# How far GpSimd may gather ahead of TensorE's transposes, and where the transposes of a tile stand

## The edit

The ring gets 14 buffers. In tile 0 GpSimd may still be 8 rows in front of the transposes, in tiles 1 to 3 it may be 12. In tiles 2 and 3 TensorE transposed quads 3 and 4 one behind the other, and quads 5 and 6 likewise; now layer-1 matmuls stand between them, and in tile 3 quad 6 comes behind feature 12. ScalarE's and VectorE's orders of `split_e(t, 6)`, `relu_h1` and `copy_h1T` follow. `LEAD0` and `LEAD` are counts of rows. The number of transposes, matmuls and gathers is the same.

```diff
--- before.py
+++ after.py
@@ -16,7 +16,9 @@
     NT = B // P
     QF = 4
     NQ = -(-F // QF)
-    RING = 8
+    RING = 14
+
+    LEAD0, LEAD = 8, 12
     SPG = 4
     ROWS = P // SPG
     NG = P // SPG
@@ -235,8 +237,9 @@
                     pool.wait_ge(ids_loaded, 16)
                 for f in quad_features(q):
                     n = t * F + f
-                    if n >= RING:
-                        old_t, old_f = divmod(n - RING, F)
+                    lead = LEAD if t else LEAD0
+                    if n >= lead:
+                        old_t, old_f = divmod(n - lead, F)
                         pool.wait_ge(transposed, old_t * (F + 1) + old_f + 1)
                     nc.gpsimd.indirect_dma_start(
                         rows[:, n % RING, :], None, tables[f],
@@ -362,13 +365,13 @@
                     split_wp()
                 split_e(t, 4)
                 split_e(t, 5)
-                if t >= 2:
+                relu_h1(u)
+                if t < NT - 1:
                     split_e(t, 6)
-                relu_h1(u)
-                if t == 1:
+                    copy_h1T(u)
+                else:
                     split_e(t, 6)
-                copy_h1T(u)
-                if t == NT - 1:
+                    copy_h1T(u)
                     relu_h2(u)
             u = NT - 1
             sums(u, 0, 2)
@@ -505,9 +508,12 @@
                     split_wp()
                 split_e(t, 4)
                 split_e(t, 5)
-                split_e(t, 6)
-                copy_h1T(u)
-                if t == NT - 1:
+                if t < NT - 1:
+                    split_e(t, 6)
+                    copy_h1T(u)
+                else:
+                    copy_h1T(u)
+                    split_e(t, 6)
                     relu_h2(u)
             u = NT - 1
             sums(u, 0, 2)
@@ -727,29 +733,28 @@
                 if u >= 1:
                     layer3(u - 1)
                 transposes(t, 3)
+                embeddings_h1(t, 4, 8)
+                transposes(t, 4)
+                embeddings_h1(t, 8, 12)
+                if t >= 2:
+                    pairs_h1(u, 0, 3)
+                transposes(t, 5)
+                if t >= 2:
+                    pairs_h1(u, 3)
+                embeddings_h1(t, 12, 13)
                 if t == 1:
-                    embeddings_h1(t, 4, 8)
-                    transposes(t, 4)
-                    embeddings_h1(t, 8, 12)
-                    transposes(t, 5)
-                    embeddings_h1(t, 12, 16)
+                    embeddings_h1(t, 13, 16)
                     pairs_h1(u)
                     transposes(t, 6)
                     embeddings_h1(t, 16, 20)
                     transpose_h1(u)
-                else:
-                    transposes(t, 4)
-                    embeddings_h1(t, 4, 12)
-                    pairs_h1(u, 0, 3)
-                    transposes(t, 5)
+                elif t < NT - 1:
+                    embeddings_h1(t, 13, 16)
                     transposes(t, 6)
-                    pairs_h1(u, 3)
-                    if t < NT - 1:
-                        embeddings_h1(t, 12, 16)
-                        transpose_h1(u)
-                        embeddings_h1(t, 16, 20)
+                    transpose_h1(u)
+                    embeddings_h1(t, 16, 20)
             u = NT - 1
-            embeddings_h1(u, 12, 13)
+            transposes(u, 6)
             transpose_h1(u - 1)
             embeddings_h1(u, 13, 14)
             layer2(u - 1)
```

## What the kernel has to compute

```python
e = jnp.stack([tbl_0[ids[:, 0]], tbl_1[ids[:, 1]], ..., tbl_26[ids[:, 26]]], axis=1)
interactions = jnp.einsum('bfd,bgd->bfg', e, e)
flat_interactions = interactions[:, _TRIU_I, _TRIU_J]
z = jnp.concatenate([e.reshape(B, -1), flat_interactions], axis=1)
h = jnp.concatenate([z, dense_ctx], axis=1)                # 512 x 3823
h = jnp.maximum(h @ W_top1 + b_top1, 0.0)                  # 512
h = jnp.maximum(h @ W_top2 + b_top2, 0.0)                  # 256
y = h @ W_top3                                             # 1
```

## Where the time went without the edit

| | |
|---|---|
| median of 3 runs | 198.52 us (195.01, 199.68, 198.52) |
| the profiled execution: its time, its span | 195.01 us, 193.2 us |
| TensorE (PE) busy | 158.7 us (82%) |
| VectorE (DVE), ScalarE (ACT), GpSimd (POOL) busy | 112.6, 102.9, 106.4 us |
| one indirect DMA's issue on POOL, x108 | 949 ns mean, mostly with 0.30 us before the next |
| a gathered row, issue to landing | 2.5 us median |
| PE's idle time before a transpose that a landing row ended | 23.1 us in 21 waits |

### Profiler output for the unedited kernel

The page is one execution under the profiler, slowest core; times in us unless marked ns, Lnnn a source line. Parts: engine busy times, 40 slices in busy tenths (PEclk is TensorE's granted clock), DMA queues, the critical chain, the costliest instruction groups (busy, mean ns, idle before and its releaser), DMA issues.

```text
span 193.2 us, 2254 instructions
## 1 busy us (share of the span) xinstructions
PE 158.7 (82%) x765; PEld 137.3 (71%) x765; DVE 112.6 (58%) x205; ACT 102.9 (53%) x196; POOL 106.4 (55%) x122
## 2 busy tenths in 40 slices
PE   0038968969788779989992999999992999999895
PEld 0015856858678669879880798999871888899893
DVE  2539999789787972146848603136748504359621
ACT  2637994984797931236893303237893305445401
POOL 5777777774477777731777764713777730021200
PEclk9999996996999999999999589999996699999999
DMA  5999999221022212110122211110111210000000
GB/s 124 323 370 371 352 398 343 73 54 44 15 54 54 56 53 54 46 41 0 54 54 58 53 45 30 48 31 13 45 53 56 54 44 0 0 0 0 3 0 0
DMA packets 9443, 16.75 MB, mean 87 GB/s; under 512 B 3604, under 2 KB 4120, under 8 KB 9304
## 3 DMA queue, kind: packets, MB, share of 16 engines
q1 hardware_dynamic: 5976, 9.53, 14.7%
q0 software_dynamic: 3456, 7.08, 13.2%
HBM read 16.61 MB, written 0.00 MB: 86 GB/s over the span
## 4 chain that ended last, share of the span: by engine, by line
PE 52%; DMA 12%; POOL 11%; ACT 9%; DVE 7%; issue 7%; ACTq 0%
DMA rows<-in_tbl,ids_sb 12%; POOL rows L241 11%; PE h_ps L567 10%; PE h_ps L568 9%; PE h_ps L569 8%; PE gram_ps L596 6%; PE tp_ps L546 4%; ACT stage_a L301 3%; PE h_ps L611 2%; PE h_ps L612 2%; PE h_ps L613 2%; DVE stage_a L424 2%; DVE e L404 2%; PE gram_ps L670 2%; ACT y L291 2%
## 5 line engine op out<-in xcount | busy, mean ns | idle before, releaser
L241 POOL DMA_INDIRECT rows<-in_tbl,ids_sb x108 | 102.5, 949 | 52.9 <-issue 26.2
L567 PE MATMUL h_ps<-w_hi,e 128*128 128x512 f32 x108 | 54.9, 508 | 0.7 <-DVE e L404 0.7
L404 DVE TENSOR_TENSOR e<-tp_ps,e 128x512 fp32r<-128x512 f32 (+1 forms) x28 | 31.7, 1147 | 34.5 <-ACT e L273 34.1
L546 PE MATMUL tp_ps<-ident,rows 128*128 128x128 f32 x108 | 25.2, 309 | 27.3 <-DMA rows<-in_tbl,ids_sb 23.1
L568 PE MATMUL h_ps<-w_lo,e 128*128 128x512 f32 x108 | 46.1, 427 | 0.0
L569 PE MATMUL h_ps<-w_hi,e 128*128 128x512 f32 x108 | 45.3, 420 | 0.0
L273 ACT ACTIVATE e<-tp_ps 128x512 fp32r<-128x512 f32 (+1 forms) x28 | 28.7, 1056 | 30.0 <-PE tp_ps L546 30.0
L546 PEld LDWEIGHTS tp_ps<-ident,rows 128*128 128x128 f32 x108 | 14.5, 149 | 35.9 <-DMA rows<-in_tbl,ids_sb 20.0
L567 PEld LDWEIGHTS h_ps<-w_hi,e 128*128 128x128 f32 x108 | 33.3, 309 | 3.3 <-DVE e L404 1.0
L568 PEld LDWEIGHTS h_ps<-w_lo,e 128*128 128x128 f32 x108 | 34.0, 315 | 0.6
L569 PEld LDWEIGHTS h_ps<-w_hi,e 128*128 128x128 f32 x108 | 33.2, 307 | 1.2
(11 more groups left out here) (67 smaller groups left out, 133.2 us busy)
## 6 DMA issues: line engine op xcount, KB each, us to landing
stage_a<-in_W_top SPq DMA_DIRECT2D x10, 512.0 KB, 5.8
w_pairs<-in_W_pairs SPq DMA_DIRECT2D x1, 1792.0 KB, 9.9
rows<-in_tbl,ids_sb POOLq DMA_INDIRECT x108, 2.5
y<-in_W_top SPq DMA_DIRECT2D x3, 512.0 KB, 10.7
w<-in_W_top SPq DMA_DIRECT2D x1, 512.0 KB, 10.4
y<-in_W_top SPq DMA_DIRECT2D x1, 256.0 KB, 4.3
out_y<-stage_a SPq DMA_DIRECT2D x4, 0.5 KB
ids_sb<-in_ids SPq DMA_DIRECT2D x1, 40.5 KB, 3.8
```

Source lines behind the costliest of these rows:

```text
L241: nc.gpsimd.indirect_dma_start(rows[:, n % RING, :], None, tables[f], bass.IndirectOffsetOnAxis(ids_sb[:, t, f:f + 1], 0)).then_inc(rows_l ...
L404: nc.vector.tensor_tensor(features(1, fs[0], fs[-1] + 1), tp_ps[k % 2][:, 0:len(fs), :], features(0, fs[0], fs[-1] + 1), ALU.subtract).the ...
L546: nc.tensor.transpose(tp_ps[k % 2][:, i, :], rows[:, n % RING, :], ident[:, :]).then_inc(transposed, 1)
L567: nc.tensor.matmul(out, hi, w_hi[:, f, :], start=f == 0, stop=False)
```

## Measured

The edit saved 8.5% of the run time.

The changed kernel took 178.34 us (median of 12 runs, 177.43 to 183.91), the kernel before 198.44 us in the same series (12 runs, 194.18 to 200.12). The profiled executions took 195.01 and 177.78 us, with spans of 193.2 and 175.9 us, so the traces account for 17.3 us. Both kernels have two groups of times some 5 us apart, and the ratio, 0.915 with a 95% interval of 0.911 to 0.918, compares the lower groups (two runs of before, seven of the changed kernel), whereas before's median lies in its upper group and the changed kernel's in its lower, so that the two medians show a larger gain (0.899).

A forecast was written before the change was run, and what follows sets the result against it. TensorE was taken to bound the kernel from tile 1 on, except where late rows left it dry; 2 us in tile 1, 3.5 + 2.3 less 1 and 3.8 + 2.3 less 1, 12 less 1, gave 187.5 us, 183 to 192.5.

The forecast's parts named there:

- the forecast of a gain: Whole kernel: 11 us less, for 187.5 us; faster by over 2% given a chance of 0.90.
- the idle time of the gap: TensorE idle for late rows, one stretch per tile: 3.5 us in tile 2, 3.8 in tile 3, all counted as gain.
- waits on VectorE: Tiles 2 and 3: waits expected to remain, 1 us taken off the gain in each.
- The way to no gain that it named: ScalarE and VectorE become the next limit, the clock still falls, kernel stays at 196 us; within 2% given 0.08.
- The clock: Tiles 2 and 3: about twelve matmuls behind the gap start 0.43 us apart instead of 0.24; some 2.3 us a tile.
- Tile 1: The lead removes only part of the wait, as the next buffer comes free with quad 1; 2 us of 3.2.
- The 1 us taken off for the late quad 6: Tiles 2 and 3: quad 6 comes late, its split close before the next gram; 1 us off the gain.

## Review

### Why the prediction was right in its mechanism and too small

The main cause, outright: in tiles 2 and 3 TensorE transposed two quads in one block, 6.0 us from the first transpose to the next layer-1 matmul, because it waited in turn for gathered rows and for the split of the quad two before; and then it ran its next matmuls at half speed. The change takes away all of it: 5.25 us of gap in each of the two tiles, and 2.2 and 1.4 us for the clock. From one transposing of h1 to the next, tile 2 went from 40.7 to 33.3 us and tile 3 from 39.9 to 33.4, and tile 1 gave another 3.3 us. These add up to the 17.3 us between the two traces (the parts to 17.4). Both edits are needed: with the longer lead alone the two tiles took 37.1 us each, with the new order alone 35.8.

- *Which way, and why:* the forecast of a gain was right. GpSimd had 25.2 us of waiting in hand and the longer lead drew on it (7.8 us are left, in a kernel 17 us shorter), the rows of tiles 2 and 3 came in time, and tile 0 did not gain. The forecast was 11 us and a time of 187.5, at best 183; it came out at 178.3, outside the range, with 17.3 us between the two traces.
- *The term that was mis-sized: the idle time of the gap.* The prediction took it as stretch less busy time, 3.5 and 3.8 us, and then took 1 us off each, expecting to keep waits on VectorE: 2.5 and 2.8 us. The gap was worth 5.25 us in either tile. First, in tile 2 the stretch of 8 us cut off the beginning of the block, a wait of 0.34 us. Second, busy time counts a transpose that stands alone with its whole 0.33 us, while four in a row occupy 0.35 us together: a row of lone transposes between waits looks like work and is mostly part of the wait. Third, nothing had to be taken off: the changed kernel has no wait for a split in this stretch, since the twelve matmuls of features 4 to 7 (3.0 us) cover the 2.25 us that showed with the lead alone.
- *The way to no gain that it named* was VectorE's and ScalarE's work as the next limit, with the clock still falling. With the lead alone that is what one sees: a wait of 2.25 us for the split, and half speed behind it. That kernel was still 9.4 us faster than before (its one fastest run against the mean of before's five), and the new order removes the wait.
- *The clock:* forecast at 2.3 us a tile, from twelve matmuls at 0.43 instead of 0.24 us. Measured, by filling the gap with idle transposes and leaving the rows late, 2.2 us in tile 2 and 1.4 in tile 3, where only some eight matmuls ran slowly. In tile 2 the granted clock was 0.50, the lower of its two levels, 1.2 GHz, from 105.6 to 112.4 us: it was 0.56 in the half microsecond from 105.5 us and 0.68 in the 0.3 us from 112.2. The Trainium skill's page "TensorE: Matmul & The Clock Gate" (section Terms) puts the penalty at the throttled time times the share of clock withheld; by that rule 6.8 us at half would be an estimate of 3.4 us. The measured 2.2 us is less: in the first 0.7 us of that stretch TensorE still waited for a row, and its layer-1 matmuls start 0.43 us apart at half and 0.24 us apart at full speed, which is less than a factor of two.
- *Tile 1:* forecast at 2 us of 3.2, since the next buffer would come free only with quad 1. It gave 3.3. Before, GpSimd stood for 4.06 us until quad 0 of tile 1 was transposed; with four rows more of lead that wait is gone. Its issue time between 40 and 50 us rose from 4.76 to 7.56 us, the steady rate, and one wait of 0.58 us for a row is left in the tile, where there had been five with 3.0 us.
- *The 1 us taken off for the late quad 6:* wrong in sign. The tail kept its 29.6 us, and in tile 3 the kernel that left quads 5 and 6 together waited 1.45 us for a row and was 1.6 us slower. Asking for the last quad later is a part of the gain.
- *The base:* the terms came from the trace of an execution of 195.0 us but were taken off a median of 198.5 us. The medians fell by 20.1 us and the traces by 17.3, so some 3 us of the distance between forecast and result are none of the sum's. The three times known beforehand (195.0, 198.5, 199.7) already showed a spread of nearly 5 us that the range should have allowed for.

The sum fell 6.3 us short of the difference between the two traces. The idle time of the gap makes 5.2 us of that (2.75 and 2.45), tile 1 makes 1.3 and the 1 us taken off makes 1.0; the clock, counted 1 us too high, goes the other way.

### What to carry to other kernels

Where an engine waits in pieces, measure the gap from the first instruction of the block that waits to the first one behind it and set it against the time that the same instructions take in a row; stretch less busy time hides a good part. A gap can be held open by two waits in turn, here for rows and for a split: a deeper ring cures only the first, and lets the engine come to the second sooner (here 1.50 us became 2.25), so look in the timeline at what ends each piece, and put independent work between the steps as well as buffers. The clock price of a gap can be measured by itself, by filling it with work that nobody reads.

### What the runs showed of the hardware

- One issue of a gather on GpSimd, 0.95 us as a rule, took 4.07 to 4.46 us in four of the seven profiled executions. It fell once in each, between 65.9 and 66.8 us. In the profile of the lead alone:

```profile
64.75 0.95 POOL L244 DMA_INDIRECT rows<-in_tbl,ids_sb  x1 [0.30 <-issue]
66.00 4.46 POOL L244 DMA_INDIRECT rows<-in_tbl,ids_sb  x1 [0.30 <-issue]
70.77 0.95 POOL L244 DMA_INDIRECT rows<-in_tbl,ids_sb  x1 [0.30 <-issue]
```

  In that profile PE then waited 4.50 us for a row of tile 1 and ran on at half speed. In the changed kernel's profile the slowest issue, at 65.55 us, took 1.33 us. Three of the four executions with a long issue took 5.8 to 6.5 us more than the fastest run of the same kernel and the fourth 2.2 us more, the three without one at most 0.8 us. The issue takes 3.1 to 3.5 us longer, and in the three a fallen clock followed. What lengthens it no run here shows, and it was not tried.
- The clock fell after a single wait of 2.25 us in tile 2 with the lead alone, and stayed at 1.00 through one of 1.45 us in tile 3 of the kernel that has the lead and only the matmuls of features 4 to 7 moved. It also stayed through waits of 0.57, 0.39 and 0.87 us, with matmuls between them, in tile 2 of the kernel with the new order alone.
- Transposes of the identity into a free part of PSUM, 0.12 us each (21 in 2.46 us), kept the granted clock at 1.00 where it had fallen to 0.50.
